# Attention with the keys on the partitions: scores that come out transposed, and row maxima from a pass of their own

## The chip, the core and the metric

The kernel runs on one core of a Trainium2 chip. Its five engines are TensorE (PE in the profile), VectorE (DVE), ScalarE (ACT), GpSimd (POOL) and SyncE (SP, which here only issues DMAs); each works through its own instructions in order and waits on semaphores for the others. The metric is the device time of one launch in microseconds; three launches of the kernel before took 1567.85, 1569.81 and 1573.38 us.

## What is computed

A small tower on x of 2 x 1024 tokens: a causal token convolution, softmax attention with 16 heads, a layer of 8 experts, linear attention, and a gated layer. The edit touches the softmax attention alone:

```python
q = jnp.einsum('bsd,hdk->bshk', x, W_Q) + b_Q        # k, v likewise; 16 heads of 64
q = _apply_rotary(q, sin, cos);  k = _apply_rotary(k, sin, cos)
scores = jnp.einsum('bqhd,bkhd->bhqk', q, k) / ATTN_SCALE
scores = jnp.where(causal[None, None], scores, -jnp.inf)
pattern = jax.nn.softmax(scores, axis=-1)
z = jnp.einsum('bhqk,bkhd->bqhd', pattern, v)
out = jnp.einsum('bqhd,hdm->bqm', z, W_O) + b_O
```

## The kernel before

All tensors stay in SBUF. Products keep almost f32 accuracy by splitting an operand into an f16 part and an f16 rest (names ending in _hi, _lo).

The attention runs over eight pairs of heads (`over_pairs`: a hardware loop of three turns with two pairs each, then two pairs written out). A pair has 32 steps, one for each of 2 batches, 8 query tiles of 128 and 2 heads. In a step the scores of one query tile against all keys up to the diagonal are made in PSUM with the queries on the partitions: `scores` (L1541, L1542, and L1545 for the mask) writes 128 to 1024 columns into two of four banks. VectorE takes the negated row maximum (L1118). ScalarE takes the exponential with that maximum as bias and the row sum as accumulator, into P (L828). Since P times V contracts over keys, every 128 x 128 block of P is then turned by TensorE (L1558, 144 blocks a pair) into banks 4 and 5; ScalarE copies the f16 part out (L836), VectorE the rest (L1128), and TensorE makes three small products per block into bank 6 (L1571). ScalarE divides by the row sum (L847), TensorE turns z (L1584), ScalarE moves it to zT (L858). At the end of a pair the output projection (L1629) adds to H (L1156).

Beside the steps, bank 7 serves the next pair: eight projections of Q and K (L1504, 512 tokens each) and four of V (L1513), one in every second step from step 3 on. ScalarE brings a Q/K projection out as qf (L814), VectorE swaps rotary partners (L1080), GpSimd multiplies with cosine and sine (L627, L630), VectorE adds (L1086), GpSimd splits (L638, L642). When all eight are done, SP copies the parts into stacked operands Q2 and K2 (`spread`, L501 to L504, eight DMAs a pair). V comes out as V_hi (L819) and V_lo (L1090).

The order of everything is the order in which each engine's program is written; a table (`UNIT_AT`) says in which step a projection stands. A wait such as `pe.wait_ge(probs_ready, ...)` holds all that is written behind it on that engine.

## Time and profile before

| | |
|---|---|
| median of three runs | 1569.81 us (1567.85 to 1573.38) |
| profiled execution, its time and its span | 1569.46 us, 1567.6 us |
| busy share PE / DVE / ACT / POOL | 81% / 64% / 49% / 30% |
| mean granted TensorE clock | 0.883 |
| chain that ended last: PE, issue, DVE, ACT | 46%, 23%, 13%, 7% |

Busy time counts an engine's instructions that compute; matmuls are pipelined, so two that overlap count once. "issue" in the chain is time in which nothing that the profile shows was waited for. A span lies 1.9 us inside the time of its execution. The attention stage is a good half of the span; the experts, the linear attention and the gated layer follow.

### The profile page before, as it was taken

Reading aid. Unit: us, or ns where it says so; the run is one execution under the profiler, and the core shown is the slowest. Engines: PE = TensorE matmul, PEld = TensorE weight load, DVE = VectorE, ACT = ScalarE, POOL = GpSimd, SP = SyncE. Lnnn points to the kernel's source line nnn. Section 1 sums busy time; section 2 is a strip of 40 time slices with the busy share of each in tenths; the row PEclk is TensorE's granted clock in tenths of the full one; section 3 lists DMA queues with packets and bytes.
Section 4 is the critical chain, followed back from the end, with each engine's and each line's share of the span. In section 5 each row is a group of like instructions: output and inputs, shape, how many; then the busy total and the mean of one; then the engine's idle time right before and its main releaser. Section 6 shows DMA issues by size and latency. Waiting matters only on the chain.

```text
span 1567.6 us, 36982 instructions
## 1 busy us (share of the span) xinstructions
PE 1274.9 (81%) x11794; PEld 864.5 (55%) x11795; DVE 1008.9 (64%) x2452; ACT 768.0 (49%) x1959; POOL 464.3 (30%) x560
## 2 busy tenths in 40 slices
PE   7857989989999898999989624999946999966675
PEld 6633655646556465565656523777734666633333
DVE  5885767757677576776767670111116888858887
ACT  2415757757577575776768341333313333342222
POOL 3143606236062361715400053000032323302111
PEclk9867999989999899999999756999978999966655
DMA  7312110201102011020200455111030000000000
GB/s 230 100 39 52 33 38 2 56 16 31 40 2 56 16 37 34 2 56 14 56 5 2 120 189 189 34 33 33 30 98 11 0 0 0 1 0 11 13 13 17
DMA packets 61682, 66.98 MB, mean 43 GB/s; under 512 B 32514, under 2 KB 51331, under 8 KB 61411
## 3 DMA queue, kind: packets, MB, share of 16 engines
q1 hardware_dynamic: 58900, 57.96, 13.5%
q0 software_dynamic: 2640, 7.21, 1.4%
q8 instruction: 79, 1.29, 0.3%
q14 instruction: 63, 0.52, 0.1%
HBM read 38.15 MB, written 10.22 MB: 31 GB/s over the span
## 4 chain that ended last, share of the span: by engine, by line
PE 46%; issue 23%; DVE 13%; ACT 7%; POOL 4%; DVEq 3%; DMA 2%; SPq 2%; ACTq 0%; POOLq 0%
PE banks L1558 8%; PE banks L1542 5%; PE banks L1541 4%; PE banks L1571 4%; PE banks L1504 4%; PE banks L1629 3%; ACT P L828 2%; PE banks L1513 2%; PE banks L1752 2%; PE banks L1545 2%; ACT PT_hi L836 2%; DVE AT_lo L1314 1%; POOL sorted_x L664 1%; ACT AT_hi L940 1%; PE banks L1472 1%
## 5 line engine op out<-in xcount | busy, mean ns | idle before, releaser
L1128 DVE TENSOR_TENSOR PT_lo<-banks,PT_hi 128x384 f16<-128x384 f32 (+3 forms) x384 | 201.2, 552 | 165.2 <-ACT PT_hi L836 165.2
L1558 PE MATMUL banks<-cst,P 128*128 128x128 f32 x1152 | 181.0, 285 | 47.4 <-ACT P L828 30.5
L836 ACT ACTIVATE PT_hi<-banks 128x384 f16<-128x384 f32 (+3 forms) x384 | 173.7, 488 | 73.5 <-PE banks L1558 69.9
L1118 DVE TENSOR_REDUCE neg_max<-banks 128x1 f32<-128x256 f32 (+7 forms) x256 | 189.8, 741 | 21.5 <-PE banks L1545 21.0
L828 ACT ACTIVATE P<-banks,neg_max 128x256 f32<-128x256 f32 (+7 forms) x256 | 190.6, 745 | 0.7 <-DVE neg_max L1118 0.5
L1558 PEld LDWEIGHTS banks<-cst,P 128*128 128x128 f32 x1152 | 130.5, 143 | 81.5 <-ACT P L828 30.3
L1541 PE MATMUL banks<-K,Q 128*128 128x512 f16 (+3 forms) x384 | 130.6, 340 | 16.7 <-DMA K<-hi 16.7
L1542 PE MATMUL banks<-lo_k,Q 64*128 64x512 f16 (+3 forms) x384 | 130.9, 341 | 0.0
L1571 PE MATMUL banks<-V_hi,PT_hi 128*128 128x64 f16 x1152 | 116.3, 194 | 9.2 <-ACT z L847 9.2
L847 ACT ACTIVATE z<-banks,inv_sum 128x64 f32<-128x64 f32 x256 | 80.4, 314 | 82.8 <-DVE inv_sum L1141 58.2
L1571 PE MATMUL banks<-V_lo,PT_hi 128*128 128x64 f16 x1152 | 116.0, 194 | 0.0
L630 POOL TENSOR_TENSOR q_sin<-q_swap,rope 128x512 f32<-128x512 f32 x56 | 86.5, 1544 | 61.3 <-DVE q_swap L1080 61.3
L1504 PE MATMUL banks<-xnT,w_qk 128*128 128x512 f16 x384 | 99.0, 399 | 5.8 <-POOL w_qk L611 3.3
L627 POOL TENSOR_TENSOR q_cos<-qf,rope 128x512 f32<-128x512 f32 x64 | 85.6, 1338 | 43.3 <-ACT qf L814 34.4
L605 POOL TENSOR_SCALAR w_qk<-w_in 128x128 f32<-128x128 f32 x32 | 8.7, 297 | 300.9 <-DMA w_in<-in_L_attn_W_K 300.9
L695 POOL TENSOR_SCALAR qz<-qkT,cst 128x256 f32<-128x256 f32 x128 | 59.0, 481 | 129.3 <-DVE qkT L1298 129.3
L1571 PE MATMUL banks<-V_hi,PT_lo 128*128 128x64 f16 x1152 | 96.1, 194 | 0.0
L1680 PE MATMUL banks<-W,xnT 128*128 x368 | 85.5, 385 | 12.4 <-issue 12.1
L1571 PEld LDWEIGHTS banks<-V_hi,PT_hi 128*128 128x128 f16 x1152 | 88.8, 99 | 11.2 <-ACT z L847 10.7
L1542 PEld LDWEIGHTS banks<-lo_k,Q 64*128 64x128 f16 x384 | 35.7, 93 | 93.8 <-issue 87.0
L1571 PEld LDWEIGHTS banks<-V_lo,PT_hi 128*128 128x128 f16 x1152 | 83.6, 99 | 0.2
L1680 PEld LDWEIGHTS banks<-W,xnT 128*128 128x128 f32 x368 | 68.0, 190 | 26.1 <-issue 17.7
(248 smaller groups left out, 3050.9 us busy)
## 6 DMA issues: line engine op xcount, KB each, us to landing
W<-in_L_ffn_W SPq DMA_DIRECT2D x16, 1024.0 KB, 10.6
x_in<-in_x SPq DMA_DIRECT2D x16, 512.0 KB, 3.5
K<-hi SPq DMA_DIRECT2D x32, 256.0 KB, 4.9
Q<-hi SPq DMA_DIRECT2D x16, 256.0 KB, 4.0
Q<-lo_q SPq DMA_DIRECT2D x16, 256.0 KB, 4.3
sorted_x<-zeros POOLq DMA_DIRECT2D x23, 128.0 KB, 3.7
xs<-sorted_x SPq DMA_DIRECT2D x23, 128.0 KB, 2.1
sorted_y<-ys SPq DMA_DIRECT2D x23, 128.0 KB, 1.7
```

Of the source, the lines that this page charges most:

```text
L627: last = nc.gpsimd.tensor_tensor(q_cos[:, m % 2, :], qf[:, m % 2, :], rope[:, 0, t0:t0 + 512], ALU.mult)
L630: last = nc.gpsimd.tensor_tensor(q_sin[:, m % 2, :], q_swap[:, m % 2, :], rope[:, 1, t0:t0 + 512], ALU.mult)
L828: nc.scalar.activation(P[:, g % 2, 0:w], bank(2 * (g % 2), 2)[:, 0:w], ACT.Exp, bias=neg_max[:, g % 4:g % 4 + 1], accum_out=row_sum[:, g % ...
L836: nc.scalar.activation(PT_hi[:, f % 4, 0:(e - a) * 128], bank(4 + f % 2)[:, 0:(e - a) * 128], ACT.Copy).then_inc(PT_hi_ready, 1)
L1118: nc.vector.tensor_reduce(neg_max[:, g % 4:g % 4 + 1], bank(2 * (g % 2), 2)[:, 0:w], AX.X, ALU.max, negate=True).then_inc(max_ready, 1)
L1128: nc.vector.tensor_tensor(PT_lo[:, f % 4, 0:(e - a) * 128], bank(4 + f % 2)[:, 0:(e - a) * 128], PT_hi[:, f % 4, 0:(e - a) * 128], ALU.sub ...
L1504: last = nc.tensor.matmul(bank(b), w_qk16[:, k, m % 2, c, :], x[:, c, m // 2 * 512:m // 2 * 512 + 512], start=(c == 0 and k == 0 and x is ...
L1541: nc.tensor.matmul(dst, Q2[:, par, h, q0:q0 + 128], K2[:, par, h, b * T + a:b * T + e], start=True, stop=False)
L1542: last = nc.tensor.matmul(dst, Q2[own, par, h, q0:q0 + 128], lo_k[own, par, b * T + a:b * T + e], start=False, stop=True)
L1558: last = nc.tensor.transpose(bank(4 + f % 2)[:, (j - a) * 128:(j - a + 1) * 128], P[:, g % 2, j * 128:(j + 1) * 128], const("ident"))
L1571: last = nc.tensor.matmul(bank(6)[:, 64 * h:64 * h + 64], PT, V[:, par, b * 8 + j, 64 * h:64 * h + 64], start=(high and j == 0 and V is V_ ...
L1680: nc.tensor.matmul(bank(6 + u)[:, 0:256], gelT[:, u, f, :], W2[:, bass.ds(e, 1), f, :].rearrange("p a f -> p (a f)"), start=(f == 0), stop ...
```

## The change

The scores are made with keys on the partitions, as K times Q, so that the exponential is already the transposed P. A step now holds two key tiles against the queries of one quad (four query tiles): 24 steps a pair, of 896, 384, 896, 384 columns for the first quad of a batch and its two heads, and of 1024, 1024, 896, 384 twice for the second. A row maximum can't be a bias per partition any more. It enters as one more row of the contraction: `Qz` holds the f16 queries in the rows of its own head and, in one row of the other half, minus the maximum; `Kz` (in the memory of XN) holds the rest of the keys and a row of ones. The row sums come as a 65th column of V that is one.

```diff
-                    nc.tensor.matmul(dst, Q2[:, par, h, q0:q0 + 128], K2[:, par, h, b * T + a:b * T + e], start=True, stop=False)
-                    last = nc.tensor.matmul(dst, Q2[own, par, h, q0:q0 + 128], lo_k[own, par, b * T + a:b * T + e],
-                                            start=False, stop=True)
...
+                    nc.tensor.matmul(dst, K2[:, par, h, keys], Q2[:, par, h, queries], start=True, stop=False)
+                    last = nc.tensor.matmul(dst, Kz[:, par, h, keys], Qz[:, par, h, queries], start=False, stop=True)
```

The maxima come from their own product of the f16 parts, in 36 tiles a pair of four 128 x 128 blocks each, queries on the partitions, read by one reduction each. Eight small reductions collect 16 x 128 maxima for a batch, TensorE turns them, ScalarE negates them into `shift`, and two DMAs lay them into the rows of Qz:

```diff
+            def tile_max(hp, k, at):
+                dve.wait_ge(tiles_scored, NM * hp + k + 1)
+                h, u = k // 9 % 2, k % 9
+                nc.vector.tensor_reduce(row_max[:, h, 4 * u:4 * u + 4], bank(at).rearrange("p (c t) -> p c t", c=4), AX.X, ALU.max).then_inc(row_max_ready, 1)
...
+            def place_shift(hp, par, b):
...
+                    sp.dma_start(Qz[row:row + 1, par, h, b * T:(b + 1) * T],
+                                 shift[8 * h:8 * h + 8, b, :]).then_inc(shift_in[b], 16)
```

The exponential has neither bias nor accumulator; its f16 part is a copy from P in SBUF, and the rest a subtraction of two SBUF operands:

```diff
+                nc.scalar.activation(P[:, s % 2, 0:w], bank(2 * (s % 2), 2)[:, 0:w], ACT.Exp).then_inc(probs_ready, 1)
...
+                nc.scalar.activation(PT_hi[:, s % 3, 0:w], P[:, s % 2, 0:w], ACT.Copy).then_inc(PT_hi_ready, 1)
...
+                nc.vector.tensor_tensor(PT_lo[:, s % 3, 0:w], P[:, s % 2, 0:w], PT_hi[:, s % 3, 0:w], ALU.subtract).then_inc(PT_lo_ready, 1)
```

P has two buffers, PT_hi and PT_lo three. A table `BESIDE` says what stands beside each step: maxima ("max"; the first batch of a pair one pair ahead in steps 11 to 19, the second in its own steps 0 to 7), the two turns of maxima ("shift", steps 8 and 20), the projections of the next pair, the turns of z and the output projections. These units share banks 6 and 7 in turn, and each waits until the unit two before it has left its bank:

```diff
+        for k in range(18):
+            BESIDE[k * 8 // 18].append(("max", 0, 18 + k))
+        BESIDE[8].append(("shift", 0, 1))
+        for k in range(18):
+            BESIDE[11 + k // 2].append(("max", 1, k))
+        BESIDE[20].append(("shift", 1, 0))
+        for m, s in enumerate((0, 2, 3, 5, 7, 9, 11, 13)):
+            BESIDE[s].append(("qk", 1, m))
+        for m, s in enumerate((12, 14, 16, 18)):
+            BESIDE[s].append(("v", 1, m))
+        for quad, s in enumerate((6, 14, 18, 26)):
...
+                for (kind, d, k), at, (kind0, d0, k0) in units:
+                    freed = {"qk": qk_biased, "v": v_split, "max": row_max_ready, "shift": shift_ready, "zt": zT_ready, "out": h_attended}
+                    pe.wait_ge(freed[kind0], PER[kind0] * (hp + d0) + k0 + 1)
```

The step loops of ScalarE, VectorE and TensorE (of the first, `exps(hp, s, first)` waits for PT_lo of step s - 2 beside the scores):

```diff
+                for s in range(NS):
+                    if s + 1 < NS:
+                        exps(hp, s + 1, first)
...
+                    high(hp, s, first)
...
+                            divide(hp, n, first)
...
+                    evac_beside(hp, par, units[s])
...
+                    low(hp, s)
+                    if not last and s - 1 in steps:
+                        swap(hp + 1, steps.index(s - 1))
+                    evac_beside(hp, par, units[s], last)
...
+                        scores(hp, par, s + 2)
...
+                    beside_steps(hp, par, units[s])
+                    if s >= 1:
+                        times_V(hp, par, s - 1)
```

SP now copies per batch as soon as four projections are done, twelve DMAs of half the size each time; a shift is placed before them in its queue (`load_proj`, `place_shift` of the second batch, w_o, two `spread`s, `place_shift` for the next pair). The bias of the heads is added to H by GpSimd instead of VectorE, sums of z are divided for four query tiles together, and w_o has two buffers. The maxima of the first batch of the first pair are a passage of their own ahead of the loop.

On TensorE, at a projection of Q or K: before, it stands behind the PV products of a step and waits for zT (the next three rows turn P).

```order
L1571 MATMUL banks<-V_hi,PT_lo 128x64 [waits PT_lo_ready]
L1571 MATMUL banks<-V_hi,PT_lo 128x64 x2
L1504 MATMUL banks<-xnT,w_qk 128x512 [waits zT_ready]
L1504 MATMUL banks<-xnT,w_qk 128x512 x5
L1558 MATMUL banks<-cst,P 128x128 [waits PT_lo_ready,probs_ready]
L1558 MATMUL banks<-cst,P 128x128 x3
L1558 MATMUL banks<-cst,P 128x128 [waits PT_lo_ready]
L1558 MATMUL banks<-cst,P 128x128 x2
L1541 MATMUL banks<-K,Q 128x512 [waits probs_ready]
```

Now, in step 2 of the first pair: two-part scores, two tiles of the maxima pass (L1636, each ahead of a mask or behind one), the projection (L1601), then the first PV product (L1677).

```order
L1659 MATMUL banks<-Q,K 128x512
L1660 MATMUL banks<-Qz,XN 128x512
L1636 MATMUL banks<-K,Q 128x128 [waits row_max_ready]
L1639 MATMUL banks<-mask,ident 128x128
L1636 MATMUL banks<-K,Q 128x384
L1636 MATMUL banks<-K,Q 128x512 [waits row_max_ready]
L1639 MATMUL banks<-mask,ident 128x128
L1601 MATMUL banks<-xnT,w_qk 128x512 [waits row_max_ready]
L1601 MATMUL banks<-xnT,w_qk 128x512 x5
L1677 MATMUL banks<-V_hi,PT_hi 128x65 [waits PT_lo_ready]
```

The projection has moved behind two tiles of the same step and waits for a row maximum.

On ScalarE, around the evacuation of such a projection (qf): before, copies of turned P, an exponential, a division, qf.

```order
L836 ACTIVATE PT_hi<-banks 128x384 [waits PV_done,probs_transposed] x2
L828 ACTIVATE P,row_sum<-banks,neg_max 128x768 [waits probs_transposed,max_ready]
L847 ACTIVATE z<-banks,inv_sum 128x64 [waits PV_done,inverse_sum_ready]
L814 ACTIVATE qf<-banks,b_in 128x512 [waits rope_terms_ready,qk_projected,qk_rotated]
L836 ACTIVATE PT_hi<-banks 128x384 [waits PV_done,probs_transposed] x2
L828 ACTIVATE P,row_sum<-banks,neg_max 128x896 [waits probs_transposed,max_ready]
L847 ACTIVATE z<-banks,inv_sum 128x64 [waits z_transposed,PV_done,inverse_sum_ready]
```

Now, from the exponential of step 2 to the division in step 3: exponential, copy, and qf between the copy of step 2 and the exponential of step 4.

```order
L901 ACTIVATE P<-banks 128x896 [waits scores_ready,PT_lo_ready]
L909 ACTIVATE PT_hi<-P 128x384 [waits probs_ready]
L901 ACTIVATE P<-banks 128x384 [waits scores_ready,PT_lo_ready]
L909 ACTIVATE PT_hi<-P 128x896 [waits probs_ready]
L888 ACTIVATE qf<-banks,b_in 128x512 [waits rope_terms_ready,qk_projected,qk_rotated]
L901 ACTIVATE P<-banks 128x1024 [waits scores_ready,PT_lo_ready]
L909 ACTIVATE PT_hi<-P 128x384 [waits probs_ready,PV_done]
```

The exponential behind qf now waits for PT_lo; before, it waited for a maximum and for the turns of P.

On VectorE, around the same place: before, rests of turned P out of PSUM, reciprocals, one maximum a step, a swap and a rotation.

```order
L1141 RECIPROCAL inv_sum<-row_sum 128x1 [waits probs_ready]
L1118 TENSOR_REDUCE neg_max<-banks 128x1 [waits scores_ready]
L1128 TENSOR_TENSOR PT_lo<-banks,PT_hi 128x384 [waits PT_hi_ready] x2
L1141 RECIPROCAL inv_sum<-row_sum 128x1 [waits probs_ready]
L1118 TENSOR_REDUCE neg_max<-banks 128x1 [waits scores_ready]
L1080 STREAM_SHUFFLE q_swap<-qf 128x512 [waits qk_biased]
L1086 TENSOR_TENSOR q_rot<-q_sin,q_cos 128x512 [waits qk_lo_ready,rope_terms_ready]
L1128 TENSOR_TENSOR PT_lo<-banks,PT_hi 128x512 [waits PT_hi_ready]
```

Now, from the maxima beside step 1 to the split of step 3:

```order
L1199 TENSOR_REDUCE row_max<-banks 128x4 [waits tiles_scored] x2
L1211 TENSOR_TENSOR PT_lo<-P,PT_hi 128x896 [waits PT_hi_ready]
L1199 TENSOR_REDUCE row_max<-banks 128x4 [waits tiles_scored] x2
L1172 TENSOR_TENSOR q_rot<-q_swap,q_cos 128x512 [waits qk_lo_ready,rope_terms_ready]
L1216 RECIPROCAL inv_sum<-banks 128x4 [waits PV_done]
L1211 TENSOR_TENSOR PT_lo<-P,PT_hi 128x384 [waits PT_hi_ready]
```

Two maxima stand between the splits, and behind them a rotation or a swap.

## Rows read from the trace of the kernel before

**Rows 1.** Busy time by stretch: span, busy us (instructions), granted clock, DMA
```profile
core 0: us, PE busy (x) PEld busy (x) DVE busy (x) ACT busy (x) POOL busy (x), PEclk, DMA share, GB/s
125.07:224.11 99.04, 92.12 (x902) 57.99 (x902) 67.50 (x150) 66.98 (x177) 40.64 (x40) 0.92 0.12 26
...
709.78:802.96 93.18, 86.82 (x896) 56.11 (x896) 67.08 (x149) 64.78 (x172) 40.51 (x40) 0.98 0.13 30
802.96:882.00 79.04, 70.31 (x746) 45.58 (x746) 57.90 (x133) 58.52 (x157) 0.00 (x0) 1.00 0.01 3
```

**Rows 2.** Chain of waits, one pair, in order: start us, us, what
```profile
321.05 4.11 issue
...
333.07 2.12 PE banks L1504 x6
...
339.18 1.31 PE banks L1504 x6
...
355.38 0.98 PE banks L1558 x7
...
378.37 1.35 PE banks L1513 x24
...
379.75 0.61 ACT V_hi L819
```

**Rows 3.** Groups by line and shape, five pairs: busy us, mean ns | idle before
```profile
L1558 PE MATMUL banks<-cst,P 128*128 128x128 f32 x720 | 112.8, 284 | 33.0 <-ACT P L828 19.3 <-issue 10.0 <-DVE H L1156 2.9
...
L1118 DVE TENSOR_REDUCE neg_max<-banks 128x1 f32<-128x512 f32 x20 | 13.5, 674 | 0.1
...
L1080 DVE STREAM_SHUFFLE q_swap<-qf 128x512 f32<-128x512 f32 x40 | 28.9, 723 | 0.0
...
L1141 DVE RECIPROCAL inv_sum<-row_sum 128x1 f32<-128x1 f32 x160 | 23.8, 152 | 0.1
...
L847 ACT ACTIVATE z<-banks,inv_sum 128x64 f32<-128x64 f32 x160 | 50.3, 314 | 54.2 <-DVE inv_sum L1141 40.6 <-PE banks L1571 10.5 <-issue 1.3
...
L814 ACT ACTIVATE qf<-banks,b_in 128x512 f32<-128x512 f32 x40 | 27.5, 688 | 31.1 <-PE banks L1504 29.2 <-POOL q_sin L630 1.8
```

**Rows 4.** The same view, stages behind attention, ScalarE and VectorE
```profile
L932 ACT ACTIVATE eT<-banks 128x512 f32<-128x512 f32 x16 | 9.3, 579 | 1.7 <-PE banks L1738 1.7
...
L940 ACT ACTIVATE AT_hi<-AT 128x512 f16<-128x512 f32 x64 | 38.5, 626 | 40.7 <-DVE AT L1308 40.7
...
L889 ACT ACTIVATE W_hi<-W 128x2048 f16<-128x2048 f32 x8 | 14.6, 1896 | 0.0
...
L1314 DVE TENSOR_TENSOR AT_lo<-AT,AT_hi 128x512 f16<-128x512 f32 x64 | 43.9, 686 | 3.3
```

**Rows 5.** The same view, first 62 us, VectorE
```profile
L1000 DVE TENSOR_TENSOR taps<-taps 128x1024 f16<-128x1024 f32 x1 | 1.2, 1224 | 0.1
```

**Rows 6.** Busy time by stretch, columns as in rows 1: clock
```profile
320.00:330.00 10.00, 5.15 (x31) 2.53 (x29) 3.23 (x10) 2.49 (x11) 2.69 (x6) 0.72 0.27 58
...
1440.00:1460.00 20.00, 12.62 (x28) 7.04 (x28) 17.93 (x69) 4.55 (x14) 3.69 (x6) 0.65 0.04 13
```

**Rows 7.** Timeline, first rotations: start us, us, engine, line, out<-in
```profile
102.10 1.26 POOL L627 TENSOR_TENSOR q_cos<-qf,rope 128x512 f32<-128x512 f32 x1
...
102.39 1.52 DVE L1098 TENSOR_TENSOR q_sin<-q_swap,rope 128x512 f32<-128x512 f32 x1
...
109.79 0.69 DVE L1098 TENSOR_TENSOR q_sin<-q_swap,rope 128x512 f32<-128x512 f32 x1
```

**Rows 8.** Timeline, end of the projections and first scores
```profile
113.05 2.48 DVE L1090 TENSOR_TENSOR V_lo<-banks,V_hi 128x512 f16<-128x512 f32 x4
113.22 0.52 SPq L501 DMA_DIRECT2D Q<-hi  x1
...
125.07 0.37 PE L1541 MATMUL banks<-K,Q 128*128 128x256 f16 x1 [16.73 <-DMA K<-hi]
```

**Rows 9.** Tile w_o: its eight loads, issue to landing
```profile
DMA to landing us min/median/max: 1.9/2.1/3.6
```

More of the change, by code:

```diff
@@ new lines, in beside @@
+        def beside(first, last):
+            table, flat = [], []
+            for s in range(NS):
+                row = [u for u in BESIDE[s] if not (first and u[1] < 0) and not (last and u[1] > 0)]
+                table.append(row)
+                flat += row
+            if last:
+                table.append(AFTER)
+                flat += AFTER
+            whole = [u for row in BESIDE for u in row]
+            before = [(k, d - 1, m) for k, d, m in whole[-2:]] if not first else [("max", 0, 17), ("shift", 0, 0)]
+            parity = 1 if first and (len(flat) - len(whole)) % 2 else 0
+            out, i = [], 0
+            for row in table:
+                out.append([])
+                for u in row:
+                    prior = before[i] if i < 2 else flat[i - 2]
+                    out[-1].append((u, 6 + (i + parity) % 2, prior))
+                    i += 1
+            return out
@@ L512, in pair @@
+            sp.dma_start(w_o[:, 0, :], wo_d[0, :, :]).then_inc(wo_in, 16)
+            sp.wait_ge(ones_set, 2)
+            spread(0, 0, 0)
+            spread(0, 0, 1)
+            place_shift(0, 0, 0)
+            def pair(hp, par, first, last):
                 if not last:
                     load_proj(hp + 1)
+                place_shift(hp, par, 1)
+                if not last:
+                    if not first:
+                        sp.wait_ge(out_projected, 8 * hp)
+                        alone(sp)
+                    sp.dma_start(w_o[:, 1 - par, :], wo_d[hp + 1, :, :]).then_inc(wo_in, 16)
@@ L1167, in _ @@
+            for k in range(18):
+                tile_max(0, k, 6 + k % 2)
+            top_scores()
+            dve.wait_ge(h_biased, 1)
             over_pairs(dve, pair)
@@ new lines, in pair @@
+            def pair(hp, par, first, last):
+                units = beside(first, last)
+                for s in range(NS):
+                    if s + 2 < NS:
+                        scores(hp, par, s + 2)
+                    elif not last:
+                        scores(hp + 1, 1 - par, s + 2 - NS)
+                    beside_steps(hp, par, units[s])
+                    if s >= 1:
+                        times_V(hp, par, s - 1)
+                    elif not first:
+                        times_V(hp - 1, 1 - par, NS - 1)
+                if last:
+                    times_V(hp, par, NS - 1)
+                    beside_steps(hp, par, units[NS])
```

548 lines of the change are left out of this document (288 added, 260 removed).

## The prediction

> **What bounds the kernel now.** I read the busy time by stretch first, then the chain of waits inside one pair of heads, then the groups by line. The attention stage runs from 125.07 to 882.00 us: seven full pairs in 677.9 us (96.8 each) and a last one in 79.0 [rows 1]. Its busiest engine is TensorE: 86.8 of 93.2 us in the seventh pair, with VectorE at 67.1 and ScalarE at 64.8. Inside a pair the chain goes mostly from TensorE to TensorE, and the transposes of P are its largest piece: seven take 0.98 us [rows 2], and 144 a pair are busy 22.6 us and cost another 6.6 us of waiting in front of them (112.8 and 33.0 over five pairs) [rows 3]. So TensorE sets the pair today, and the edit removes its largest item. The question is what sets the pair afterwards.
>
> **What goes and what comes.** Gone per pair: the 144 transposes, the accumulator reads of the exponentials, and a per-row bias. New on TensorE: the maxima pass, 36 tiles of 512 columns in f16 with masks, plus 24 steps of two-part scores as before. By the pace of six 512-column products in 1.31 us [rows 2], a tile is 0.22 us and a mask some 0.05, so about 9.5 us come for 22.6 that go. TensorE is relieved. VectorE pays 36 reductions of 0.67 us instead of 32 of widths from 128 to 1024, the split of P over the same 18,432 columns, and the swaps, rotations and sums as before: I add 72 us a pair, against 67. ScalarE comes to about 60. None of these three sums is above 96.8, so by busy time alone the pair would shrink. The order decides.
>
> **The new loop.** Each pair has 24 steps s of 896, 384 or 1024 columns (call them A, B, C; eight of each). In order, ScalarE does exp of s+1, the f16 copy of s, the divisions, and then what stands beside step s; VectorE does the split of s, a swap, what stands beside s, a rotation. P has two buffers, so exp of s+2 must wait for the split of s, and the split of s for the copy of s: exp, copy and split follow one another. Their prices, at 0.83 and 1.05 ns a column between rows: exp 0.579 us at 512 columns, so A 0.90, B 0.47, C 1.00; copy out of SBUF 0.626 at 512 and 1.896 at 2048, so 0.95, 0.52, 1.05 [rows 4]; split of two SBUF operands 1.224 at 1024 [rows 5] and 0.686 at 512 [rows 4], so 1.09, 0.55, 1.22. The sum over a pair is 8 x (2.37 + 2.52 + 2.86) = 62.0 us. Hand-overs of about 0.03 us (378.37 + 1.35 to 379.75 [rows 2]) and the overlap of neighbours cancel.
>
> **What stands in that loop.** The work beside a step uses banks 6 and 7 in turn, and a unit waits until the one two before it has left its bank. In steps 0, 2, 3, 5, 7, 11, 13 the row is maximum, maximum, projection of Q or K. The projection needs the bank of the first maximum of its own step, which VectorE takes only after the split of that step; and ScalarE, in order, stands at the evacuation of that projection before it may do the next exp. So these pieces lie end to end between a split and the next exp: 0.67 (maximum [rows 3]) + 1.31 (projection [rows 2]) + 0.69 (evacuation [rows 3]) + 0.12 of hand-overs = 2.79 us. Seven of them, with one more maximum in step 0 (0.6) and a swap ahead in step 3 (0.72, pitch 0.65 [rows 3]): 20.8 us. The V projections in steps 12, 14, 16, 18 likewise: 0.67 + 1.35 + 0.61 + 0.12 = 2.75 [rows 2, 3], with swaps ahead in two: 12.3. The turn of z (four transposes at the pace of rows 2, 0.6, and a 512-column evacuation, 0.69) adds 0.65 behind a projection three times, and 2.7 alone in step 6: 4.6. The two shifts: eight small reductions, which I put at 1.2 us together (not in the trace; an estimate from a VectorE instruction on one column, 0.152 [rows 3]; 0.8 to 1.6), a transpose of 0.3, a copy of 0.3, the swap once: 4.5. Steps where VectorE's own row or the four divisions (0.314 each [rows 3]) are longer than ScalarE's: 3.5. Together 45.7 us, and the pair is 62.0 + 45.7 = 107.7. The PV products, the maxima's tiles and the scores two steps ahead run on TensorE beside the bare loop and cost nothing while TensorE keeps its clock (adder 3).
>
> **Three adders, not in the trace of before.** (1) Operands of the next pair: the first maximum for it stands in step 11, and its twelve copies start only when SP has placed the shift of step 8 and GpSimd has finished the fourth Q/K unit: a swap (0.7) and three GpSimd instructions of about 1.2 each [rows 7] after the split of step 8, and SP's load of w_o, 4.7 us. SP now issues 24 copies and four shift rows a pair instead of eight copies, at 0.5 us and more each [rows 8]; only weight loads, needed a pair later, queue behind them. Before, 2 MB went from 113.22 until TensorE started at 125.07, 11.85 us [rows 8]; 1.5 MB take 9 to 11. Step 11 is 10.5 us after that split, so TensorE stalls 3 us (0 to 5); I take 3. VectorE and ScalarE stand behind it. (2) The split now reads two SBUF operands, while GpSimd is busy 40.6 us a pair [rows 1]. A VectorE product of two SBUF operands took 1.52 us beside GpSimd's q_cos and 0.69 alone [rows 7]. I take 2 us a pair (0 to 6), since q_cos and q_sin start right behind a split and mostly end before the next. (3) TensorE idles in each step. In the stage at 1440 it is busy 12.62 of 20 us and granted 0.65, where the pairs before have it busy 86.8 of 93.2 and granted 0.98 [rows 1]; after the loop's turn at 320 it is 0.72 [rows 6], and six products then took 2.12 us instead of 1.31 [rows 2]. At 1.2 GHz all the way the eleven projections and z cost 16 us more, at 2.4 GHz nothing; I take 2, since half of TensorE's work remains in each step.
>
> The Trainium skill, "SBUF — State Buffer", section "Who interferes with whom", says that a VectorE instruction with two SBUF inputs and a GpSimd instruction that reads SBUF exclude one another for the whole instruction. The pair of durations in rows 7 agrees. Taken as blind chance, the rule would cost 24 splits x 0.36 (40.6 of 114) x 0.65 (half a GpSimd instruction of 1.3) = 5.6 us a pair instead of 2, and the sum would be 25 us more; it speaks against the change, as the split read PSUM before.
>
> **Before the loop and after it.** VectorE is free at 115.5 [rows 8], then 18 maxima at 0.6, the first shift (1.9) and its placing (two issues of 0.5 [rows 8] and a landing of 2.1 [rows 9]) bring the first scores to 131.5, against 125.07. The bias of the heads goes to GpSimd, hidden under those maxima; without that cover its 4096 columns would cost some 10 us once, at 1.26 us for 512 [rows 7]. The first split ends 4.3 us later (scores 0.9, exp A and B, copy A, split A), at 135.8. The last pair has no projections, and no maxima but its own: 62 + 2 turns of z (4.1) + a shift (1.9) + 3 + a tail of 5 = 76. The loop turns twice, at 4.1 us of issue each [rows 2]. Sum: 135.8 + 7 x 114.7 + 76 + 8 = 1022.7, against 882.0: 140.7 us later. Everything after is unchanged, so 1569.5 (the profiled execution, 1567.6 of span; the median is 1569.8) becomes 1710 us.
>
> **Rivals.** *The engines overlap.* If the projections and their evacuations come early, with the bank free before the split ends, the 45.7 us leave the loop and VectorE's 72 us with the stall of 3 set the pair: 135.8 + 7 x 75 + 76 + 8 = 745, that is 1432 us. For it: every engine's own sum is below today's 96.8. Against it: the bank of the projection is freed by VectorE behind the split, in program order. It decides from 94.6 us a pair on, where 135.8 + 7 x 94.6 + 84 is 882; that is, when 20 of the 52 us above the bare loop are hidden. *Half hidden*: a pair of 90 to 105, 1540 to 1640 us; the case of no change lies in it. *The clock falls*: TensorE at 1.2 GHz through the stage, 107.7 + 3 + 2 + 16 = 128.7 a pair, 1808 us; rows 6 speak for it at 63% busy, the stretch between 125 and 882 against it. *The change does not do what it says*: the maxima aren't ahead, and a shift lands late; then each of two per pair holds TensorE some 4 us, 56 in all, 1766 us; the placing has two steps of slack, so this is inside the forecast's range.
>
> **How the numbers follow.** Forecast, 1640 to 1770: 0.57, with the late shift in it. Clock: 0.13. Half hidden: 0.14, of which 0.04 faster, 0.05 same, 0.05 slower. Overlap: 0.16. That gives faster 0.20, same 0.05, slower 0.75; a measurement of this kernel tells about 0.3% from no change. The range from 1530 to 1810 leaves out the overlap (0.16) and a little above.
>
> **What would show it.** ScalarE idle before the evacuation of Q and K, ended by the projection, about 2 us each; TensorE idle before L1601, ended by VectorE's row maxima; a pair of 105 to 125 us; TensorE waiting once a pair for the copies into Q and K. Wrong, if TensorE's projection starts before the split of its own step ends, or if VectorE is busy over 85% of a pair.

## The result, and the profile after

| | before | after |
|---|---|---|
| median | 1571.39 us | 1746.01 us (1745.24 to 1748.21) |
| ratio, 95% interval | | 1.1116 [1.1091, 1.1141] |
| span of the profiled execution | 1567.6 us | 1743.9 us |
| one pair, mean of five | 97.1 us | 119.3 us |
| last addition of attention to H ends | 881.7 us | 1058.3 us |
| from there to the end | 685.9 us | 685.6 us |

The change makes the kernel 11% slower, and all of it lies in attention. The forecast was 1710 us; the pair was put at 114.7 us and the end of attention at 1022.7. One launch of e9 below ran in a slower state (1773.29 us at a granted clock of 0.754, against 0.851 to 0.858 in its other five), and its time there is the median of those five. From the page of the kernel after, the span and the engines:

```profile
span 1743.9 us, 34043 instructions
PE 1208.5 (69%) x11394; PEld 832.9 (48%) x11395; DVE 1014.1 (58%) x2227; ACT 671.2 (38%) x1365; POOL 497.8 (29%) x566
```

No engine is at its limit. The busy time of five pairs (columns as in [rows 1]), from one load of w_o to the fifth after it, after and then before:

```profile
197.25:793.82 596.57, 402.69 (x4225) 265.92 (x4223) 332.10 (x599) 265.32 (x491) 205.12 (x201) 0.89 0.14 32
```

```profile
224.11:709.78 485.67, 440.80 (x4480) 282.64 (x4480) 334.83 (x741) 326.90 (x862) 203.24 (x200) 0.97 0.13 29
```

TensorE works 80.5 us a pair (402.69 / 5) where it worked 88.2, as intended, and ScalarE 53.1 for 65.4; VectorE is where it was, 66.4 for 67.0. TensorE's granted clock is lower, 0.89 for 0.97. But the pair has grown from 97.1 to 119.3 us, and TensorE is idle for a third of it. What each waits for in these five pairs stands in the view of waits (who waits <- for what: us in all, times, longest), after and then before:

```profile
ACT qf L888 <- PE banks L1601: 147.5, 38, 9.6
DVE PT_lo L1211 <- ACT PT_hi L909: 140.7, 93, 3.7
ACT V_hi L893 <- PE banks L1610: 81.4, 20, 5.2
PEld banks L1601 <- DVE row_max L1199: 50.0, 30, 3.0
PE banks L1636 <- DMA XN<-lo_k: 29.1, 5, 7.0
```

```profile
DVE PT_lo L1128 <- ACT PT_hi L836: 108.2, 97, 5.7
ACT qf L814 <- PE banks L1504: 29.2, 25, 4.1
ACT V_hi L819 <- PE banks L1513: 13.3, 20, 1.0
```

ScalarE stands before projections of Q, K and V for 45.8 us a pair ((147.5 + 81.4) / 5); before, it was 8.5 us a pair ((29.2 + 13.3) / 5). TensorE in turn stands before the projection until a row maximum is read, and VectorE before the split until ScalarE's copy; most of this last wait was there before (108.2 us of 140.7). One link of that ring in the timeline, a step with a projection (start us, us, engine, line; idle before and what ended it in brackets):

```profile
457.34 0.56 DVE L1211 TENSOR_TENSOR PT_lo<-P,PT_hi 128x384 f16<-128x384 f32 x1 [0.43 <-ACT PT_hi L909]
457.82 1.28 DVE L1199 TENSOR_REDUCE row_max<-banks 128x4 f32<-128x512 f32 x2
458.56 1.47 PE L1601 MATMUL banks<-xnT,w_qk 128*128 128x512 f16 x6 [1.24 <-DVE row_max L1199]
460.19 0.69 ACT L888 ACTIVATE qf<-banks,b_in 128x512 f32<-128x512 f32 x1 [2.06 <-PE banks L1601]
460.77 0.48 ACT L901 ACTIVATE P<-banks 128x384 f32<-128x384 f32 x1
...
461.14 0.95 ACT L909 ACTIVATE PT_hi<-P 128x896 f16<-128x896 f32 x1
462.12 1.09 DVE L1211 TENSOR_TENSOR PT_lo<-P,PT_hi 128x896 f16<-128x896 f32 x1 [2.42 <-ACT PT_hi L909]
```

Split, first of two maxima, projection, evacuation, exponential, copy, split: each begins where the one before it ends, on three engines, and none of these seven works beside another for more than some 0.1 us. From the end of the split (457.90) to the exponential (460.77) are 2.87 us; the prediction put 2.79 there. The prologue held a surprise. VectorE's last split of the first rotation took 9.28 us, against 0.68 for its neighbours:

```profile
117.44 0.68 DVE L1191 TENSOR_TENSOR lo_q<-q_rot,hi 128x512 f16<-128x512 f32 x1
...
118.57 8.80 POOL L729 TENSOR_TENSOR H<-H,b_o 128x4096 f32<-128x4096 f32 x1
118.64 9.28 DVE L1191 TENSOR_TENSOR lo_k<-q_rot,hi 128x512 f16<-128x512 f32 x1 [0.51 <-POOL hi L716]
127.84 1.27 DVE L1199 TENSOR_REDUCE row_max<-banks 128x4 f32<-128x512 f32 x2
```

### The profile page after: what moved, and what is told of

Same layout as the page of the kernel before. It is cut to its first block and busy times, and to the rows that moved or that the text cites. A ratio compares the mean times of both kernels' runs of the same rounds, so it can differ in the third digit from the quotient of the medians.

```text
span 1743.9 us, 34043 instructions
## 1 busy us (share of the span) xinstructions
PE 1208.5 (69%) x11394; PEld 832.9 (48%) x11395; DVE 1014.1 (58%) x2227; ACT 671.2 (38%) x1365; POOL 497.8 (29%) x566
## 5 line engine op out<-in xcount | busy, mean ns | idle before, releaser
L1211 DVE TENSOR_TENSOR PT_lo<-P,PT_hi 128x1024 f16<-128x1024 f32 (+1 forms) x192 | 189.8, 989 | 228.6 <-ACT PT_hi L909 228.5
L1199 DVE TENSOR_REDUCE row_max<-banks 128x4 f32<-128x512 f32 x288 | 184.5, 680 | 30.6 <-PE banks L1636 29.7
L1636 PE MATMUL banks<-K,Q 128*128 128x256 f16 (+3 forms) x480 | 120.0, 325 | 113.8 <-DMA XN<-lo_k 56.7
L901 ACT ACTIVATE P<-banks 128x1024 f32<-128x1024 f32 (+1 forms) x192 | 154.8, 807 | 62.4 <-DVE PT_lo L1211 31.4
L909 ACT ACTIVATE PT_hi<-P 128x1024 f16<-128x1024 f32 (+1 forms) x192 | 161.1, 840 | 0.0
L1601 PE MATMUL banks<-xnT,w_qk 128*128 128x512 f16 x384 | 120.7, 466 | 57.3 <-DVE row_max L1199 56.0
L1659 PE MATMUL banks<-Q,K 128*128 128x512 f16 (+3 forms) x384 | 133.3, 347 | 18.8 <-ACT P L901 9.9
L1677 PE MATMUL banks<-V_hi,PT_hi 128*128 128x65 f16 x1152 | 136.1, 202 | 13.8 <-DVE PT_lo L1211 13.8
L1677 PE MATMUL banks<-V_lo,PT_hi 128*128 128x64 f16 x1152 | 135.4, 200 | 0.0
L1677 PE MATMUL banks<-V_hi,PT_lo 128*128 128x65 f16 x1152 | 134.9, 200 | 0.0
L1660 PE MATMUL banks<-Qz,XN 128*128 128x512 f16 (+3 forms) x384 | 129.9, 345 | 0.0
L1677 PEld LDWEIGHTS banks<-V_hi,PT_hi 128*128 128x128 f16 x1152 | 113.7, 103 | 25.7 <-DVE PT_lo L1211 16.2
L1636 PEld LDWEIGHTS banks<-K,Q 128*128 128x128 f16 x480 | 48.0, 106 | 161.0 <-DVE row_max L1199 74.7
L1677 PEld LDWEIGHTS banks<-V_lo,PT_hi 128*128 128x128 f16 x1152 | 113.2, 104 | 17.2 <-issue 6.3
L1677 PEld LDWEIGHTS banks<-V_hi,PT_lo 128*128 128x128 f16 x1152 | 112.7, 102 | 0.0
L1601 PEld LDWEIGHTS banks<-xnT,w_qk 128*128 128x128 f16 x384 | 38.8, 113 | 119.8 <-DVE row_max L1199 70.0
L1791 PE MATMUL banks<-W,xnT 128*128 x368 | 85.5, 385 | 12.3 <-issue 12.3
## 6 DMA issues: line engine op xcount, KB each, us to landing
W<-in_L_ffn_W SPq DMA_DIRECT2D x16, 1024.0 KB, 10.5
```

Of the source, the lines that this page charges most:

```text
L901: nc.scalar.activation(P[:, s % 2, 0:w], bank(2 * (s % 2), 2)[:, 0:w], ACT.Exp).then_inc(probs_ready, 1)
L909: nc.scalar.activation(PT_hi[:, s % 3, 0:w], P[:, s % 2, 0:w], ACT.Copy).then_inc(PT_hi_ready, 1)
L1199: nc.vector.tensor_reduce(row_max[:, h, 4 * u:4 * u + 4], bank(at).rearrange("p (c t) -> p c t", c=4), AX.X, ALU.max).then_inc(row_max_rea ...
L1211: nc.vector.tensor_tensor(PT_lo[:, s % 3, 0:w], P[:, s % 2, 0:w], PT_hi[:, s % 3, 0:w], ALU.subtract).then_inc(PT_lo_ready, 1)
L1601: last = nc.tensor.matmul(bank(b), w_qk16[:, k, m % 2, c, :], x[:, c, m // 2 * 512:m // 2 * 512 + 512], start=(c == 0 and k == 0 and x is ...
L1636: last = nc.tensor.matmul(dst, Q2[:, par, h, b * T + q * 128:b * T + (q + 1) * 128], K2[:, par, h, b * T + ks[0] * 128:b * T + (ks[-1] + 1 ...
```

## The experiments

Three theories for the long pair. **A**: the order. A projection stands on TensorE behind a maximum of its own step, that maximum on VectorE behind the split, and the evacuation on ScalarE ahead of the next exponential. **B**: the buffers. P has two, so exponential, copy and split follow one another anyhow. **C**: the operands of the next pair land too late for the maximum in step 11. Later **D** came for the prologue: the bias of H on GpSimd holds VectorE's split. The kernel before took 1566.92 to 1571.39 us at the median beside these runs, so a difference between two rows of the table is good to about 5 us. In it "pair" is the mean distance of w_o's loads over five pairs (six in e7, e11 and e12; in e4 four, as its first load stands apart).

| run | edit | us | ratio, 95% interval | pair |
|---|---|---|---|---|
| after | | 1746.01 | 1.1116 [1.1091, 1.1141] | 119.3 |
| e1 | projections first | 1646.69 | 1.0506 [1.0488, 1.0525] | 105.1 |
| e2 | next pair's maxima later | 1702.48 | 1.0864 [1.0844, 1.0885] | 112.9 |
| e3 | three P | 1717.76 | 1.0946 [1.0921, 1.0972] | 116.3 |
| e4 | no maxima | 1428.76 | 0.9117 [0.91, 0.9133] | 76.1 |
| e5 | e1 + e2 + e3 | 1619.64 | 1.0327 [1.0303, 1.0351] | 102.7 |
| e6 | bias later, one count short | 1745.73 | 1.1108 [1.1076, 1.114] | |
| e7 | e5 + turns and output projections ahead of maxima | 1562.68 | 0.9953 [0.9938, 0.9969] | 94.9 |
| e8 | e7 + evacuations a step later | 1637.03 | 1.0432 [1.0409, 1.0456] | 105.4 |
| e9 | bias later | 1735.27 | 1.105 [1.1024, 1.1075] | 119.1 |
| e10 | turns first, alone | 1710.5 | 1.0905 [1.0879, 1.093] | 114.7 |
| e11 | e7 + bias later | 1554.7 | 0.9903 [0.9883, 0.9922] | 94.9 |
| e12 | e11 + third unit behind P V | 1540.28 | 0.9811 [0.9793, 0.983] | 93.4 |

**e1, the projections first in their step.**

```diff
+        for row in BESIDE:
+            row.sort(key=lambda u: u[0] not in ("qk", "v"))
         AFTER = [("zt", 0, 3), ("out", 0, 6), ("out", 0, 7)]
```

> The projections of Q, K and V stand first in the row beside their step, ahead of the maxima; all else as in the changed kernel. Theory A (ScalarE stands at the evacuation of a projection whose bank is freed only behind the split of the same step, so 2 us and more per projection lie in the loop): a projection then needs a bank freed one step earlier, eleven of twelve leave the loop, 119 us a pair become about 87, and the time falls by seven times 32 us to about 1520 us; ScalarE's idle time before qf falls from 207 us to under 60. Theory B (the two buffers of P set the loop: exp, copy and split follow one another): no change in the pair, 1735 to 1755 us. Theory C (the operands of the next pair come too late in step 11): no change, 1735 to 1755 us.

It gave 99.3 us, the most of any single edit that keeps the maxima: A's mechanism is there, at under half of what A forecast (14.2 us a pair where it put 32). What of it stays is seen in the same view of e1 over the same stretch (197.25 to 793.82):

```profile
ACT V_hi L895 <- PE banks L1612: 82.7, 24, 9.7
ACT zT L933 <- PE banks L1687: 55.6, 23, 5.3
ACT qf L890 <- PE banks L1603: 36.2, 28, 4.2
PE banks L1638 <- DMA XN<-lo_k: 33.3, 6, 6.6
```

The wait for Q and K has fallen from 147.5 to 36.2 us, over half a pair more. V and the turns of z are left, and the operands that land late. The timelines say the same by step. Take the distance from the end of one split to the end of the next, mean of five pairs, and subtract the prediction's price of the bare loop for that step, its exponential, copy and split: by this estimate the seven steps with maxima and a projection of Q or K cost 29.3 us a pair in the changed kernel and 17.6 in e1, the four with V 14.0 and 12.3. Why the steps with V hardly gain was not tested.

**e2, the next pair's maxima from step 13 on, three to a step.**

```diff
-            BESIDE[11 + k // 2].append(("max", 1, k))
+            BESIDE[13 + k // 3].append(("max", 1, k))
```

> The 18 maxima of the next pair's first batch stand three to a step in steps 13 to 18 instead of two to a step in 11 to 19. Theory C (late operands): TensorE's wait for the copies, 7 us a pair, goes, and the time falls by 35 to 50 us, to about 1700 us. Theory A expects the same from step 11, and in addition that the projections of steps 11 and 12, now alone in their rows, leave the loop (4 us a pair less), while those of 13, 14, 16 and 18 wait for a second maximum (0.6 us each, 2.4 a pair more): about 1685 us. Theory B: no change, 1735 to 1755 us.

43.5 us less, as C forecast (about 1700 us; A had put 1685, counting on the freed projections too); the pair is 6.4 us shorter, and TensorE's wait for the copies goes from the 29.1 above to

```profile
PE banks L1636 <- DMA XN<-lo_k: 8.6, 6, 2.5
```

**e3, three buffers for P.**

```diff
-            P = sb("P", [128, 2, T], stack=st)
+            P = sb("P", [128, 3, T], stack=st)
...
-                if not first or s >= 2:
-                    act.wait_ge(PT_lo_ready, NS * hp + s - 1)
+                if not first or s >= 3:
+                    act.wait_ge(PT_lo_ready, NS * hp + s - 2)
...
```

Exponential, copy and split take `s % 3` for their buffer of P.

> P has three buffers instead of two, so that an exponential waits for the split of three steps before instead of two. Theory B (the two buffers of P set the loop): the pair falls from 119 us to the sum of ScalarE's own work or VectorE's, 72 to 80 us, and the time to about 1450 us. Theory A: ScalarE still stands at each projection, so only the steps without one gain the split (0.55 to 1.2 us in some eight steps), 8 us a pair at most: 1690 to 1735 us. Theory C: no change.

28 us less, inside A's range and far from B's 1450 us. B is not what makes the kernel slow: with a third buffer the exponential waits for a split one step older, but ScalarE still stands before the projections of Q and K, for 162.8 us over the same stretch.

**e4, the maxima left out.** The maxima units, the shifts and their placing are gone, and the exponential takes `scale=0.05` so that nothing overflows; the row maximum is not subtracted.

```diff
-        for k in range(18):
-            BESIDE[k * 8 // 18].append(("max", 0, 18 + k))
-        BESIDE[8].append(("shift", 0, 1))
-        for k in range(18):
-            BESIDE[11 + k // 2].append(("max", 1, k))
-        BESIDE[20].append(("shift", 1, 0))
```

> The maxima are left out: no maxima pass, no reductions, no shift is made or placed (the row stays zero, and the exponential has a scale of 0.05 in its place, so that nothing overflows). The projections, splits, copies and two-buffered P stay. Theory A: with no maximum ahead of them the projections find their bank free a step before, and the pair falls to the bare loop with a few steps of VectorE and the divisions, 66 to 75 us, about 1390 to 1440 us after the maxima of the first pair are gone too. Theory B (the loop through P is what costs): the pair stays above 100 us, over 1600 us. Theory C: only the stall in step 11 goes, about 1690 us.

With the same two P buffers and the same evacuations a pair is 76.1 us. So the maxima cost 43.2 us a pair here, though TensorE and VectorE had room for them: 36 reductions are some 24.5 us of VectorE (0.680 each). How the 43.2 us divide between their work and the waits that they cause, this run can't tell, as both go. It is a mark for what a better order can hope for, not a bound. It also shows a price that grows as the waits go: by shape, VectorE's splits in e4 (busy, mean ns) take

```profile
L1201 DVE TENSOR_TENSOR PT_lo<-P,PT_hi 128x1024 f16<-128x1024 f32 x56 | 78.5, 1402 | 50.7 <-ACT PT_hi L900 50.7
L1201 DVE TENSOR_TENSOR PT_lo<-P,PT_hi 128x896 f16<-128x896 f32 x57 | 77.2, 1354 | 54.6 <-ACT PT_hi L900 54.6
L1201 DVE TENSOR_TENSOR PT_lo<-P,PT_hi 128x384 f16<-128x384 f32 x56 | 50.1, 895 | 46.4 <-ACT PT_hi L900 45.5
```

where the undisturbed ones take 1.22, 1.09 and 0.56 us, and those of the kernel after, five pairs,

```profile
L1211 DVE TENSOR_TENSOR PT_lo<-P,PT_hi 128x1024 f16<-128x1024 f32 x40 | 48.7, 1218 | 10.6 <-ACT PT_hi L909 10.5
L1211 DVE TENSOR_TENSOR PT_lo<-P,PT_hi 128x896 f16<-128x896 f32 x40 | 44.8, 1120 | 74.4 <-ACT PT_hi L909 74.4
L1211 DVE TENSOR_TENSOR PT_lo<-P,PT_hi 128x384 f16<-128x384 f32 x40 | 25.9, 646 | 55.9 <-ACT PT_hi L909 55.9
```

Above the undisturbed times these are 0.9 us a pair (119.4 less 40 x 2.87, over 5). GpSimd's share in it can be read from e4's whole timeline: 105 of its 192 splits begin while a GpSimd instruction runs and take 0.45 us more than undisturbed on the mean; the other 87 take no more than undisturbed.

**e5, the three edits together.**

> The three earlier edits together: projections first in each step, the next pair's maxima from step 13 on, a third buffer for P. Each alone gave back 98, 43 and 28 us. If they remove separate waits, the sum 169 comes off: some 1575 us. If they shorten the same waits (the projection that stands behind a late maximum is the one that the second edit also frees), 1600 to 1640. Theory A (ScalarE's in-order evacuations) expects 1570 to 1610, with VectorE's waits for PT_hi the largest of what is left; if VectorE's total work were the bound, nothing under 1646.

126 us of the 171 that they gave singly (99.3 + 43.5 + 28.3), so the edits shorten partly the same waits; A's own range, 1570 to 1610, was missed by 10 us. A likely place of the overlap, not tested by itself, is step 11: e1 frees its projection, which e2 also moves apart from the late operands.

**e6, the bias of H behind the split, and e9, the same with the right count.** ScalarE gives `qk_lo_ready` one count at the start, so the eighth comes one split too soon. e6 waits for `NQK`, e9 for `NQK + 1`:

```diff
             rotate(0, True)
             pool.wait_ge(xn_ready, TILES)
+            pool.wait_ge(qk_lo_ready, NQK + 1)
```

> One edit to the changed kernel: GpSimd's bias add on H (8.80 us) waits until VectorE's last two-operand split of the first rotation is done. Theory D (the shared port: the bias held the split `lo_k` for 9.28 us, ahead of the first pair's first maximum): that split takes 0.7 us again, the first split of attention ends 7 to 9 us earlier than 152.2, the whole gains 6 to 9 us (ratio 1.106 to 1.108 for 1.1116). Rival E (the start is late because of the slow clock and the 18 maxima, and the bias only filled a wait): within 2 us of the changed kernel. Rival F (the reductions are held in the split's place): one L1199 row of some 9 us, nothing gained.

e6 moved nothing: its trace has the same pair of rows 0.9 us later (GpSimd 119.48, 8.80 us; the split 119.55, 9.28 us). So it says nothing for or against D; its 1745.73 us are a second reading of the changed kernel, with launches from 1735.72 to 1752.20.

> One edit to the changed kernel: GpSimd's bias add on H waits for the ninth count of `qk_lo_ready` (ScalarE gives that semaphore one count at the start, so that the eighth, which the earlier run waited for, comes one split too soon and changed nothing there: 119.48 GpSimd's bias, 119.55 the split, 9.28 us). Theory D (both engines read two operands and one holds the other): the split lo_k takes 0.7 us, the first pair's maxima start some 8.6 us sooner beside a bias of 8.8 us, the whole gains 7 to 9 us. Rival F (the one-operand reductions are held too): one row of L1199 of some 9 us in its place, nothing gained. Rival H (the pairs absorb it, as the pairs start with operands that land late): the first split is earlier, the whole not.

10.5 us less than e6, with 1730.29 to 1739.47 us in the five launches; in the two profiled executions attention's last addition to H ends 8.2 us earlier (1051.4 for 1059.6). The timeline of e9:

```profile
118.53 0.69 DVE L1192 TENSOR_TENSOR lo_k<-q_rot,hi 128x512 f16<-128x512 f32 x1 [0.51 <-POOL hi L716]
119.14 0.68 DVE L1200 TENSOR_REDUCE row_max<-banks 128x4 f32<-128x512 f32 x1
...
119.40 8.82 POOL L730 TENSOR_TENSOR H<-H,b_o 128x4096 f32<-128x4096 f32 x1 [0.90 <-issue]
...
142.26 1.18 DVE L1212 TENSOR_TENSOR PT_lo<-P,PT_hi 128x896 f16<-128x896 f32 x1 [9.21 <-ACT PT_hi L910]
```

The split takes 0.69 us again, the bias its 8.82 beside the maxima, and the first split of attention ends at 143.44 instead of 152.21. The reductions beside the bias are not held (0.68 us). D holds, F and H fall. The Trainium skill, "SBUF — State Buffer", section "Who interferes with whom", has both: two SBUF inputs against a GpSimd instruction that reads SBUF exclude one another for the whole of it, with the later one waiting, and a reduction takes no part. Both agree with these rows (9.28 against 0.69; 0.68 beside the bias).

**e7, the turns of z and of the maxima ahead of the maxima as well** (with e6's wait, which does nothing). The same key also puts the output projections ahead of the maxima:

```diff
+            row.sort(key=lambda u: (u[0] == "max") + (u[0] not in ("qk", "v")))
```

> As the run before in this call, and the z turns and the turn of the maxima stand ahead of the row's maxima too, and the bias of H waits as in the first run of this call. Theory A: 4 turns a pair that waited some 1.5 to 2.5 us each (51 us of waits of zT over 4.7 pairs after the first edit alone) give 3 to 8 us a pair, with 8 us at the start: 30 to 60 us under the run before it. Rival (these waits are overtaken by others): only the 8 us of the start.

57 us less than e5, and for the first time a kernel with its maxima is faster than before: 1562.68 us, 0.5%. The 57 us came without the 8 us of the start that the expectation counted in. A pair is 94.9 us; the prediction put the point from which the sign turns at 94.6. **e10** is nearly this edit alone in the changed kernel: the turns stand first, here ahead of the projections of Q, K and V too, and the output projections stay where they were:

```diff
+        for row in BESIDE:
+            row.sort(key=lambda u: u[0] not in ("zt", "shift"))
```

> One edit to the changed kernel: the turns of z and of the maxima stand first in their step, the projections stay behind the maxima. Added to three other edits this gave 57 us (1619.64 to 1562.68). Theory A with independent waits: 35 to 60 us here too, 1685 to 1710. Rival: in the changed kernel the step's length is set by the projections that follow in the same steps (14 and 18 hold both), so that only steps 6 and the carried one gain: 10 to 30 us.

35.5 us, at the lower end of A's range. The four turns of z and the two shifts stand in the ring too. In e7 a like edit was worth more (57); whether that comes from the projections, which no longer stand behind the maxima there, or from the output projections that moved with the turns, no run separates.

**e8, the evacuation of a projection one step later**, between the exponential of s + 2 and the copy of s + 1:

```diff
                         exps(hp + 1, 0, False)
+                    evac_beside(hp, par, [u for u in units[s - 1] if u[0][0] in ("qk", "v")] if s else [])
                     high(hp, s, first)
...
-                    evac_beside(hp, par, units[s])
+                    evac_beside(hp, par, [u for u in units[s] if u[0][0] not in ("qk", "v")])
```

> As the run before in this call, and ScalarE evacuates the projections of step s between exp s+2 and copy s+1 in place of right behind copy s, so that TensorE has a whole step to finish them. Theory A in its narrow form (ScalarE stands in its order before a projection that TensorE has not finished): ACT's waits for the projections of Q, K and V nearly go, 5 to 8 us a pair, 1480 to 1540 us in all, below the kernel before. Rival G (the bank that is freed a step later then stops TensorE, and P V behind it): no gain or a loss of up to 40 us against the run before, with PE's waits for ACT qf or DVE V_lo in place of ACT's for PE.

74 us more than e7: A in its narrow form is wrong. Four pairs of e7, and then of e8, in the view of waits:

```profile
ACT qf L891 <- PE banks L1604: 42.8, 20, 6.9
ACT V_hi L896 <- PE banks L1613: 42.2, 16, 4.3
...
PEld banks L1639 <- ACT qf L891: 17.8, 24, 1.3
...
PEld banks L1639 <- DVE V_lo L1179: 13.7, 12, 1.6
...
ACT P L904 <- PE banks L1663: 9.5, 4, 2.5
...
ACT zT L934 <- PE banks L1688: 5.8, 4, 1.5
```

```profile
ACT zT L934 <- PE banks L1689: 47.2, 16, 5.0
...
PEld banks L1640 <- ACT qf L891: 30.0, 24, 2.7
PEld banks L1640 <- DVE V_lo L1180: 29.5, 12, 3.2
...
ACT P L904 <- PE banks L1664: 26.1, 10, 6.0
...
ACT qf L891 <- PE banks L1605: 16.3, 15, 4.8
...
ACT V_hi L896 <- PE banks L1614: 2.5, 8, 0.3
```

ScalarE's waits for the projections do go, from 85 us to 19. But the bank is now freed a step later, TensorE stands before the next unit in its place (31.5 us become 59.5 here), and what it does behind that comes later: ScalarE now stands before the turns of z (47.2 us for 5.8) and the scores (26.1 for 9.5 in the row shown). Rival G holds, with 34 us more than the 40 it allowed. It is the ring of two banks together with the order on ScalarE, not that order alone.

**e11, e7 with the bias really behind the split.**

> The four edits that gave 1562.68 us, with the bias really behind the last split. Theory D: 7 to 9 us less, 1553 to 1556, ratio 0.989 to 0.991. Rival H or F: 1560 to 1565.

8.0 us less than e7, as D expected: the pairs do not absorb the hold, it shows in the whole time.

**e12, the third and later units of a step behind the product with V.**

```diff
-                    beside_steps(hp, par, units[s])
+                    beside_steps(hp, par, units[s][:2])
                     if s >= 1:
                         times_V(hp, par, s - 1)
...
+                    beside_steps(hp, par, units[s][2:])
```

> As the run before in this call, and a step's third and later pieces of beside work (maxima that wait in TensorE's queue for the bank of the first) are queued behind the product with V. From the waits of L1639 for ACT qf, DVE V_lo, H and row_max (some 100 us of TensorE's waits over 5.8 pairs, 17 us a pair, of which the projections' and turns' share is about 12): theory A (TensorE's in-order waits hold the product, and so the split's release) expects 4 to 8 us a pair, 1495 to 1525 us. Rival (these waits lie beside ScalarE and VectorE, whose chain exp, copy, split sets the step): within 10 us of the run before.

14.4 us less than e11, between the two expectations: it fits waits of TensorE that held the product in part and lay beside ScalarE and VectorE for the rest. At 1540.28 us this is the fastest kernel of the study that keeps the maxima, 1.9% under the one before. Five of its pairs:

```profile
274.44:740.93 466.49, 369.54 (x4223) 252.03 (x4222) 344.25 (x599) 263.40 (x491) 218.78 (x200) 0.95 0.18 41
```

TensorE works 73.9 us of 93.3 (88.2 of 97.1 before): the work that the change removes is really gone, and even with this order most of it is paid back in waiting. Its splits of 896 columns take 1.354 us, as in e4:

```profile
L1214 DVE TENSOR_TENSOR PT_lo<-P,PT_hi 128x896 f16<-128x896 f32 x40 | 54.2, 1354 | 24.2 <-ACT PT_hi L912 24.0
```

## Why the prediction was right, and where it was not

**Direction and cause.** The step that carried it, that projections and their evacuations lie "end to end between a split and the next exp", is shown twice: by the ring in the timeline, and by e1, where moving nothing but the projections gives 99 us back. That is 14.2 us a pair of the 33.1 that the prediction put there (20.8 + 12.3); e1 doesn't confirm the price. Together with e2, e3, the turns, the bias and the third unit, the order takes back more than the change lost (e12), with the same work in it. That the 45.7 us put between split and exponential nearly equal ScalarE's 45.8 us of waits for projections is chance: the first also holds maxima and turns.

**The size.** Attention ended 35.6 us later than forecast (1058.3 against 1022.7). By the prediction's own steps:

| step | forecast | measured | difference |
|---|---|---|---|
| first split ends | 135.8 | 152.2 | +16.4 |
| seven pairs and the loop's turns | 810.9 | 830.0 (152.2 to 982.2) | +19.1 |
| last pair and tail | 76 | 76.1 | +0.1 |

*The start* holds the step that failed: "The bias of the heads goes to GpSimd, hidden under those maxima". It was not hidden; it stood beside the one VectorE instruction with two SBUF operands that was left, a moment ahead of the maxima. The prediction had seen the effect in [rows 7], priced it for the pairs, and did not look for it here. It cost 8.6 us (9.28 - 0.69), and in e9 the split takes 0.69 us again. Its fallback price, "some 10 us once", was near, by luck, as it was meant for the addition itself without cover. The rest: without the hold that split would have ended at 119.3 (118.64 + 0.69), 3.8 us behind the 115.5 of the forecast; why the rotations end later stays open. The 18 maxima take 13.2 us (127.84 to 141.02) instead of 10.8, at a granted clock of 0.50, that is at 1.2 GHz:

```profile
125.00:152.00 27.00, 16.11 (x62) 6.20 (x63) 16.50 (x28) 3.69 (x5) 5.96 (x8) 0.50 0.32 73
```

The shift and its placing take 4.4 us (141.02 to 145.46) instead of 5.2, and the first scores to the end of the first split 6.8 instead of 4.3, with a load of ScalarE's table in it, 1.28 us, that was not in the sum.

*The pair*, 118.6 with the loop's turns in it against 114.7 without. The turns cost less than forecast: in two of six pairs the last step was 1.2 and 1.8 us longer, some 3 us in all instead of 8; why was not tested. Of the adders,

- (1) late operands: TensorE waits 5.8 us a pair (29.1 / 5), forecast 3 (0 to 5). The mechanism was right; the term was too small, and the wait lies above its range. e2, which takes most of it away, gives 6.4 us a pair.
- (2) the split's two SBUF operands: 0.9 us a pair, forecast 2 (0 to 6). The rule's blind chance gave 5.6. In this order the rotations on GpSimd mostly start behind a split and end before the next. As the waits shrink the price rises: e4's three rows are 205.8 us for 169 splits, 44 above the undisturbed times, over 7 pairs 6.3 a pair. Blind chance with e4's own share of GpSimd (busy 200.55 us of 304.24) would be an estimated 10.3.
- (3) the clock: granted 0.89 in the five pairs instead of 0.97 before. Six products of a projection take 1.99 us on the mean of 40 (1.47 the fastest) against 1.54 before, those of V 1.68 against 1.50: 8 x 0.45 + 4 x 0.18 = 4.3 us a pair, forecast 2. (The sum itself had 1.31 from [rows 2], which is a projection's piece of the chain; whole ones took at least 1.46 before.) All five of step 11, behind TensorE's own wait for the late operands, take 2.42 us or more, so that adder (1) feeds this one in part; ten others, in steps 0 to 9, do too. One of step 11:

```profile
328.64 2.74 PE L1601 MATMUL banks<-xnT,w_qk 128*128 128x512 f16 x6 [0.25 <-DVE row_max L1199]
```

Together 11.0 instead of 7. What is left, 118.6 less 11.0 and the turns' 0.4, is 107.2, forecast 107.7; but the agreement is partly luck. By the same estimate from the distances between splits as in e1, the two shifts cost 3.5 us (forecast 4.5), while the steps that the prediction priced at 3.5 us together cost 7.7, 2.5 of them in step 4, which holds no projection of Q, K or V.

**The rivals.** "The engines overlap" could not hold in this order; the reason given against it, the bank that VectorE frees behind the split, fits e1, where the projections no longer stand behind their own step's maxima. Its deciding point, 94.6 us a pair, was near: at 94.9 e7 is 0.5% faster than the kernel before. Two misses cancel in that: e7's first split ends 16.0 us later than forecast (151.8), and its last pair and tail take 63.7 us where 84 stood with the loop's turns. That its price of 75 us a pair is near what the loop takes without any maxima (76.1 in e4) is chance, as the 75 held VectorE's 36 reductions. "Half hidden" at 90 to 105 us a pair is not this kernel, but e5 (102.7) and e12 (93.4) lie in it. The clock fell less than its rival's 128.7 us a pair. The late shift did not come: the waits for it are small in every pair.

```profile
PE banks L1659 <- DMA Qz<-shift: 2.9, 4, 0.7
```

**What would show it.** All four signs are there: ScalarE's wait for Q and K was expected at about 2 us each and is 3.9 on the mean (147.5 / 38): 2.06 in the step shown above, up to 9.6 in step 11, where the late operands are in it; TensorE's wait for row maxima, a pair of 105 to 125 us, and one wait a pair for the copies came as said. The two signs of being wrong did not: VectorE is busy 56% of a pair, and in the timeline of five pairs 35 of 40 projections of Q and K start 0.66 us or more after the split of their step has ended. The other five are those of step 9, which has no maximum and which the prediction left out of its seven; they start 0.8 to 1.7 us before that end.

## What to carry to other kernels

Busy sums said that the pair would shrink, and the work did shrink; what set the time was the order of pieces in queues that are worked in order. When a change puts a piece whose result another engine waits for behind a piece that waits itself, follow the ring through all engines and add what lies in it end to end. The remedy that worked here is the order itself: to put first what another engine stands before, and later what can wait, with one more buffer and one wait, took 206 us from this change (e12), more than the 175 it had lost. And moving a wait to another engine is no remedy while the buffer that it frees is in the same ring (e8).

Before an instruction is moved to another engine to be hidden, look at each instruction that it will lie beside, and not only at the time that is free.

## What was not expected of the hardware

One GpSimd addition of 4096 columns held a VectorE subtraction of 512 for its whole length (9.28 us instead of 0.69), and let 0.68 us reductions pass at their usual pace. The holding goes both ways. In e12 a rotation on GpSimd that starts inside a split takes 2.12 us for 1.27 and ends 1.13 us after that split, so it did little or nothing until then (the split itself began beside another GpSimd instruction and takes 2.04 us for 1.09):

```profile
283.48 2.04 DVE L1214 TENSOR_TENSOR PT_lo<-P,PT_hi 128x896 f16<-128x896 f32 x1
284.53 2.12 POOL L707 TENSOR_TENSOR q_cos<-qf,rope 128x512 f32<-128x512 f32 x1
```

On the mean q_cos takes 1.559 us there, where it took 1.271 in the kernel after, in the same shape and count,

```profile
L705 POOL TENSOR_TENSOR q_cos<-qf,rope 128x512 f32<-128x512 f32 x40 | 50.8, 1271 | 149.5 <-ACT qf L888 149.5
```

```profile
L707 POOL TENSOR_TENSOR q_cos<-qf,rope 128x512 f32<-128x512 f32 x40 | 62.4, 1559 | 37.8 <-ACT qf L891 37.8
```

so part of what a better order gains is lost to this holding.
